# Conditioning products on four column strips and later in the order, the inverse spread in one pass, the key weight transposed on TensorE

## The chip, the cores and the metric

The kernel runs on one core of one Trainium2 chip. The metric is device time in microseconds (us) of one execution; lower is better. Before the change the median of three runs is 879.48 us (878.06 to 879.95).

## What is computed

The reference is one block of an adaptively conditioned transformer: a linear attention and a gated feed-forward part with a Hadamard transform, both on layer-normalised input that is scaled and shifted by a projection of a conditioning vector. Cut to what matters:

```python
# x (4, 512, 512), c (4, 512), wmod (512, 6*512), q_w, k_w, v_w, o_w (512, 512)
mod = (silu(c) @ wmod).reshape(4, 6, 1, -1)
sa, ca, ga, sb, cb, gb = (mod[:, i] for i in range(6))
ga = (2 * (ga >= 0) - 1) * maximum(abs(ga), 0.25)      # gb in the same way
h = layernorm(x) * (1 + ca) + sa
q, k, v = heads(h @ q_w.T + q_b), heads(h @ k_w.T + k_b), heads(h @ v_w.T + v_b)
qp, kp = elu(q) + 1, elu(k) + 1                        # 16 heads of 32
kv = einsum('bhsd,bhse->bhde', kp, v)
z = einsum('bhsd,bhd->bhs', qp, kp.sum(axis=2))
attn = einsum('bhsd,bhde->bhse', qp, kv) / (z + 1e-6)
x = x + ga * (merge_heads(attn) @ o_w.T + o_b)
h = layernorm(x) * (1 + cb) + sb
x = x + gb * (fwht(silu(h @ W1.T) * (h @ W3.T)) @ W2.T)   # W1, W3 (2048, 512)
```

## The kernel before

Everything is written out by hand, instruction by instruction, for five engines; semaphores carry each dependence, and each engine runs its list strictly in the written order. SyncE (SP) issues every DMA, on one queue. A float32 product is made of three products of halves ("hi" and "lo", `three`, lines 531 to 535), so each weight and each activation is split: ScalarE (ACT) rounds it to `hi`, VectorE (DVE) or GpSimd (POOL) subtracts to get `lo`.

**The order by batch.** TensorE (PE) goes through the four batches b. For each it makes four K tiles, four V tiles and four Q tiles (`project_tile`, 12 products of 128x512 each), the product of keys and values (`key_values`), and the output tiles of the batch before (kind "o"). Between them stand, for batch b - 1, the normaliser z and four `attend` steps, one after the last K tile and one after each of the first three V tiles. An `attend` first spreads the reciprocal of z (16 heads) over 128 partitions, by two products with the 0/1 table `spread_r` on 16 partitions (lines 613 and 614, for the hi and the lo half), then makes the three products of the attention.

**The feed-forward weight W2** is transformed in eight chunks of 64 columns on the way: chunk n is loaded (SP, line 394), transposed (DVE, 1031) and split (ACT 847, DVE 1037), multiplied by a Hadamard matrix on PE (`hadamard(n)`, 644 to 651), scaled (ACT, 854), put through four butterfly steps (351) and stored (SP, 398). The buffer `c_tr` is one: chunk n + 1 is transposed into it only when chunk n's store has landed (line 1030). PE takes `hadamard(2b)` after the second Q tile of batch b and `hadamard(2b + 1)` after the first K tile of batch b + 1.

**The conditioning** needs six sections of 512 columns of `wmod`. Sections 0 and 1 (shift and scale ahead of the attention) come first: `mod_rows` (661) makes 4x512 rows by four float32 products with the 4-column stationary `cT`, ACT copies them and eight small transposes turn them into columns `modc`. Sections 2 and 5 (the gates) are `mod_rows` too, at b = 0 after the K tiles (700) and after the second V tile (706); DVE's `gate` makes five steps on each. Sections 3 and 4 are `mod_columns` (653, 16 products with `wmod` as the stationary and 4 columns moving), at b = 0 in the output stage (727) and at b = 1 after the first K tile (693). All four go through the one buffer `wmx`, so a section is loaded when the one before was used (SP, 453 to 461).

**The weights** q, k, v, o are loaded as 32x32 blocks (`load_weight`, 16 DMAs of 64 KB each in pieces of 128 bytes), transposed inside the blocks by DVE (1021), rounded by ACT (860) and subtracted by DVE or POOL (1025, 1386).

Where the first K tiles are handed on, DVE waits for three things (lines 1170 to 1172):

```python
dve.wait_ge(ld_kb, 16)
dve.wait_ge(ld_vb, 16)
dve.wait_ge(mask_ready, 1)
```

After the batches the feed-forward part runs, 64 rounds of products that the change does not touch.

Of the kernel before, what the change touches and what calls it, by code (L numbers as in the profile page):

```python
# [47 lines left out]
def build(nc, x, q_w, q_b, k_w, k_b, v_w, v_b, o_w, o_b, W1, W2, W3, c, wmod, out):  # L48
# [5 lines left out]
    with ctx:  # L54
# [60 lines left out]
        wtr = put("wtr", [P, KT, D], F32, r_a + KT * TILE)  # L115

# [14 lines left out]
        ga_bc = new("ga_bc", [P, 2, D])  # L131
# [19 lines left out]
        inv_hi = new("inv_hi", [NH, S], F32R)  # L151
        r_inv = region(TILE)
        inv32 = put("inv32", [NH, S], F32, r_inv)
        inv_lo = put("inv_lo", [NH, S], F32R, r_inv)
        spread_r = new("spread_r", [NH, KT, P], F32R)
        spread32 = put("spread32", [NH, KT, P], F32, r_c)
# [4 lines left out]
        cT = new("cT", [P, KT * NB])  # L161
# [35 lines left out]
        kv_bank = bank[4:8]  # L197
        gate_ps, up_ps = pj
# [17 lines left out]
        mod_ps, mod_ready, g_step, wm_used = sem("mod_ps"), sem("mod_ready"), sem("g_step"), sem("wm_used")  # L216
# [87 lines left out]
        raw_of = {KW: raw0, VW: raw1, QW: raw0, OW: raw0}  # L304

        raw_slot = {KW: (0, 1), VW: (1, 1), QW: (0, 2), OW: (0, 3)}
# [66 lines left out]
        def _(sp):  # L373
# [67 lines left out]
            load_weight(KW)  # L441
# [5 lines left out]
            sp.wait_ge(w_tr, KT)  # L447
# [17 lines left out]
            sp.wait_ge(st_g, 16)  # L465
            load_ga(0)
            load_ga(1)
            for b in range(NB):
# [25 lines left out]
                if b == 0:  # L494
                    sp.wait_ge(wmx_used, 4)
                for t in range(TT):
# [33 lines left out]
        def _(pe):  # L530
# [62 lines left out]
            def normaliser(b):  # L593

                pe.wait_ge(st_split, b + 1)
                if b == 0:
                    pe.wait_ge(mod_ready, 3)
# [6 lines left out]
            def attend(b, g):  # L604
# [8 lines left out]
                nc.tensor.matmul(zi[:, :], spread_r[:, g, :], inv_hi[:, :], start=True, stop=False)  # L613
                nc.tensor.matmul(zi[:, :], spread_r[:, g, :], inv_lo[:, :], start=False, stop=True)
# [3 lines left out]
            def key_values(b):  # L618
# [5 lines left out]
                if b >= 1:  # L624
                    pe.wait_ge(st_step, 3 * KT * b)
                    pe.wait_ge(val_dve, dve_at[("a", b - 1, KT - 1)] + 1)
                else:
                    pe.wait_ge(v_ones, 1)
                    pe.wait_ge(g_step, 7)
# [23 lines left out]
            def mod_columns(w, o, s):  # L653

                for m in range(KT):
                    for k in range(KT):
                        mm = nc.tensor.matmul(o[:, (s * KT + m) * NB:(s * KT + m + 1) * NB], w[:, k, m * P:(m + 1) * P],
                                              cT[:, k * NB:(k + 1) * NB], start=(k == 0), stop=(k == KT - 1))
                return mm

            def mod_rows(w, o, loads=None):

                for k in range(KT):
                    if loads:
                        pe.wait_ge(loads[k], 16)
                    mm = nc.tensor.matmul(o[0:NB, :], cT[:, k * NB:(k + 1) * NB], w[:, k, :], start=(k == 0), stop=(k == KT - 1))  # L666
                return mm

# [9 lines left out]

            for i in range(2):
                pe.wait_ge(mod_row, i + 1)  # L680
                for m in range(KT):
                    n = (i * KT + m) * NB
                    mm = nc.tensor.transpose(bank[5][:, n:n + NB], gr[:, i, m * P:(m + 1) * P], ident[0:NB, 0:NB])
            mm.then_inc(wm_used, 1)
            transposes("h", 0, xa)

            for b in range(NB):
                if b >= 1:
                    normaliser(b - 1)
                for t in range(TT):  # L690
                    project_tile("k", b, t)
                    if t == 0 and b == 1:
                        pe.wait_ge(ld_wmx, 64)
                        mod_columns(wmx, ab, 0).then_inc(wmx_used, 1)
                    if t == 0 and b >= 1:
                        hadamard(2 * b - 1)
                if b >= 1:
                    attend(b - 1, 0)
                if b == 0:
# [17 lines left out]
                for t in range(TT):  # L717
# [8 lines left out]
                    if b == 0 and t == 0:  # L726
                        pe.wait_ge(ld_wmx, 48)
                        pe.wait_ge(st_step, 3 * KT)
                        mod_columns(wmx, zb, 0).then_inc(wmx_used, 1)
# [52 lines left out]
        def _(act):  # L782
# [56 lines left out]
            def inverse_hi(b):  # L839
# [3 lines left out]
                nc.scalar.activation(inv_hi[:, :], inv32[:, :], ACT.Copy).then_inc(inv_hi_done, 1)  # L843
# [14 lines left out]
            def weight_to_hi(i, kt):  # L858
                act.wait_ge(w_tr, KT * i + kt + 1)
# [10 lines left out]
            nc.scalar.activation(cT[:, :], bank[4][:, 0:KT * NB], ACT.Silu).then_inc(cT_ready, 1)  # L870
            act.wait_ge(cT_ready, 1)
            for i in range(2):
                act.wait_ge(wm_used, i + 1)
                nc.scalar.activation(gr[:, i, :], pj[i][0:NB, :], ACT.Copy).then_inc(mod_row, 1)
            weight_to_hi(KW, 0)
            act.wait_ge(mod_ready, 2)
            for kt in range(KT):
                modulate("h", 0, range(kt, kt + 1))
                if kt + 1 < KT:
                    weight_to_hi(KW, kt + 1)  # L880
            for b in range(NB):
                if b >= 1:
                    normaliser_epsilon(b - 1)
                for t in range(TT):
                    if t == 1 and b >= 1:
                        inverse_hi(b - 1)
                    feature_exp(("k", b, t))
# [8 lines left out]
                for t in range(TT):  # L896
                    if b >= 1:
                        to_hi(("a", b - 1, t))
                    if t == 0:
                        to_hi(("k", b, TT - 1))  # L900
                    value_hi(b, t)
# [17 lines left out]
                if b + 1 < NB:  # L919
                    modulate("h", b + 1)  # L920
# [55 lines left out]
        def _(dve):  # L976
# [39 lines left out]
            def weight_transpose(i, kt):  # L1016
                n, loads = raw_slot[i]
                dve.wait_ge(ld_raw[n][kt], 16 * NQ * loads)
                if i >= 1:
# [481 lines left out]
```

## Time and profile before

| | us |
|---|---|
| median of 3 runs | 879.48 |
| lowest and highest | 878.06, 879.95 |
| span of the profiled execution, first to last instruction | 877.0 |
| median less that span: what lies around it | 2.5 |
| PE busy | 824.5 (94%) |
| DVE busy | 476.1 (54%) |
| ACT busy | 276.0 (31%) |
| POOL busy | 402.1 (46%) |
| feed-forward part, from the first product (331.32) to the end | 545.7 |

The rows further down are copied from the profile of one execution. Times are us from the span's start. A row of a timeline has the start, the duration, the engine, the line of the kernel, the operation, what it writes and reads, the count of records merged, and in brackets how long the engine had been idle before it and what ended that. A product in the rows overlaps the next, so the distance of two starts tells what one costs, not its duration. The granted clock of TensorE is given as a share of 2.4 GHz: 1.00 is 2.4 and 0.50 is 1.2 GHz.

### The profile page before, as it was taken

The numbers are of one execution on the slowest core, as the hardware profiler recorded it, in microseconds if no ns is written. First come the engines' busy times: TensorE is split into PE (matmuls) and PEld (weight loads), VectorE is DVE, ScalarE is ACT, GpSimd is POOL, SyncE is SP. The second block draws the span as 40 slices with busy tenths as digits, with TensorE's granted clock in tenths as the row PEclk, the third lists the DMA queues.
The fourth block names the chain that finished last, engine by engine and source line by source line (L and its number), as shares of the span: only waits on it lengthen the run. The fifth ranks groups of instructions, "written<-read, shape, count | busy, mean of one in ns | idle before, by whom it ended". The sixth has DMA issues, their size and how long they took to land.

```text
span 877.0 us, 10733 instructions
## 1 busy us (share of the span) xinstructions
PE 824.5 (94%) x3597; PEld 648.7 (74%) x3597; DVE 476.1 (54%) x685; ACT 276.0 (31%) x437; POOL 402.1 (46%) x295
## 2 busy tenths in 40 slices
PE   6869799899899788999999999999999999999997
PEld 2438578678678566878888888888888888888885
DVE  5539777887887987644433433433433433433333
ACT  3525456356356244332212212212212211212111
POOL 2331672972972774664343343343343343343232
PEclk9889699999999898999999999999999999999999
DMA  7856522332255435510210200200210210000112
GB/s 202 164 127 121 151 76 39 88 113 53 42 135 128 152 109 150 132 31 1 56 16 1 58 16 0 57 15 0 56 16 0 56 16 0 24 0 0 49 49 96
DMA packets 172476, 56.87 MB, mean 65 GB/s; under 512 B 155148, under 2 KB 155152, under 8 KB 172440
## 3 DMA queue, kind: packets, MB, share of 16 engines
q1 hardware_dynamic: 172440, 56.42, 26.6%
q8 instruction: 19, 0.31, 0.1%
q14 instruction: 17, 0.14, 0.1%
HBM read 43.79 MB, written 12.60 MB: 64 GB/s over the span
## 4 chain that ended last, share of the span: by engine, by line
PE 77%; DVE 11%; SPq 5%; issue 3%; ACT 2%; POOL 1%; DMA 1%; POOLq 0%; DVEq 0%; ACTq 0%
PE bank L533 24%; PE bank L534 24%; PE bank L535 24%; SPq L378 4%; DVE c_tr L351 3%; DVE c_pp L351 3%; PE bank L637 1%; SPq L394 1%; DVE xt L360 1%; PE bank L613 1%; DVE xa L1003 1%; DVE ot L1118 1%; PE bank L666 1%; DMA wmx<-in_L_wmod_dram 1%; POOL h_lo L1382 1%
## 5 line engine op out<-in xcount | busy, mean ns | idle before, releaser
L367 POOL TENSOR_TENSOR x1res<-x1res,ot 128x512 f32<-128x512 f32 x126 | 163.1, 1294 | 197.7 <-DVE ot L1300 187.5
L533 PE MATMUL bank<-h_hi,f_hi 128*128 128x512 f32 x512 | 202.6, 396 | 5.3 <-DVE ot L1118 2.9
L535 PE MATMUL bank<-h_hi,f_lo 128*128 128x512 f32 x512 | 201.9, 394 | 0.0
L534 PE MATMUL bank<-h_lo,f_hi 128*128 128x512 f32 x512 | 201.6, 394 | 0.0
L1300 DVE TENSOR_TENSOR ot<-bank,gb_bc 128x512 f32<-128x512 f32 x128 | 87.9, 691 | 97.2 <-POOL x1res L367 59.4
L1314 DVE TENSOR_TENSOR hid<-bank,gate 128x512 f32<-128x512 f32 x64 | 44.2, 691 | 167.7 <-PE bank L535 166.9
L533 PEld LDWEIGHTS bank<-h_hi,f_hi 128*128 128x128 f32 x512 | 96.7, 189 | 29.0 <-DVE ot L1118 3.3
L535 PEld LDWEIGHTS bank<-h_hi,f_lo 128*128 128x128 f32 x512 | 96.7, 189 | 21.9
L534 PEld LDWEIGHTS bank<-h_lo,f_hi 128*128 128x128 f32 x512 | 96.8, 189 | 21.6
L952 ACT ACTIVATE gate<-bank 128x512 f32<-128x512 f32 x64 | 38.2, 597 | 231.0 <-PE bank L535 231.0
L533 PE MATMUL bank<-f_hi,hd_hi 128*128 128x512 f32 x256 | 100.0, 391 | 0.0
L535 PE MATMUL bank<-f_hi,hd_lo 128*128 128x512 f32 x256 | 99.8, 390 | 0.0
L534 PE MATMUL bank<-f_lo,hd_hi 128*128 128x512 f32 x256 | 99.7, 389 | 0.0
L956 ACT ACTIVATE hd_hi<-hid 128x512 fp32r<-128x512 f32 x64 | 40.5, 632 | 182.0 <-DVE hid L1314 182.0
L1366 POOL TENSOR_TENSOR f_lo<-ftr,f_hi 128x1024 fp32r<-128x1024 f32 x15 | 36.4, 2428 | 107.0 <-ACT f_hi L864 107.0
L1316 DVE TENSOR_TENSOR hd_lo<-hid,hd_hi 128x512 fp32r<-128x512 f32 x64 | 46.0, 719 | 44.7 <-ACT hd_hi L956 44.7
L1382 POOL TENSOR_TENSOR h_lo<-val,h_hi 128x512 fp32r<-128x512 f32 x32 | 45.3, 1430 | 29.6 <-ACT h_hi L789 29.2
L533 PE MATMUL bank<-w_hi,h_hi 128*128 128x512 f32 x128 | 52.4, 409 | 4.3 <-DVE lin L1045 3.0
L534 PEld LDWEIGHTS bank<-f_lo,hd_hi 128*128 128x128 f32 x256 | 48.1, 188 | 10.1
L533 PEld LDWEIGHTS bank<-f_hi,hd_hi 128*128 128x128 f32 x256 | 48.1, 188 | 10.1
L535 PEld LDWEIGHTS bank<-f_hi,hd_lo 128*128 128x128 f32 x256 | 48.0, 188 | 10.1
L534 PE MATMUL bank<-w_lo,h_hi 128*128 128x512 f32 x128 | 51.6, 403 | 0.0
(154 smaller groups left out, 1271.2 us busy)
## 6 DMA issues: line engine op xcount, KB each, us to landing
fraw<-in_L_ffn_W_dram SPq DMA_DIRECT2D x256, 32.0 KB, 1.9
wmx<-in_L_wmod_dram SPq DMA_DIRECT2D x4, 1024.0 KB, 5.2
c_raw<-in_L_ffn_W_dram SPq DMA_DIRECT2D x64, 64.0 KB, 2.6
w_hadamard_scratch<-c_tr SPq DMA_DIRECT2D x8, 512.0 KB, 3.9
xt<-_attn_hidden_states_dram SPq DMA_DIRECT2D x16, 256.0 KB, 2.8
x_scratch<-xt SPq DMA_DIRECT2D x16, 256.0 KB, 3.2
x1res<-x_scratch SPq DMA_DIRECT2D x4, 1024.0 KB, 6.8
f2raw<-w_hadamard_scratch SPq DMA_DIRECT2D x8, 512.0 KB, 3.7
```

The source lines that it names most:

```text
L351: eng.tensor_tensor(o[:, :, u, :], a[:, :, 0, :], a[:, :, 1, :], (ALU.add, ALU.subtract)[u]).then_inc(chunk_step, 1)
L367: eng.tensor_tensor(xr, xr, ot[:, t % 2, :], ALU.add).then_inc(added, 1)
L533: nc.tensor.matmul(o, l_hi, r_hi, start=first, stop=False)
L534: nc.tensor.matmul(o, l_hi, r_lo, start=False, stop=False)
L535: return nc.tensor.matmul(o, l_lo, r_hi, start=False, stop=last)
L952: nc.scalar.activation(gate32[:, :], gate_ps[:, :], ACT.Silu).then_inc(gate_used, 1)
L956: nc.scalar.activation(hd_hi[:, i, :], hid32[:, :], ACT.Copy).then_inc(hid_hi, 1)
L1300: nc.vector.tensor_tensor(ot[:, t % 2, :], out_ps[t][:, :], gb_bc[:, b, :], ALU.mult).then_inc(contrib, 1)
L1314: nc.vector.tensor_tensor(hid32[:, :], up_ps[:, :], gate32[:, :], ALU.mult).then_inc(up_used, 1)
L1316: nc.vector.tensor_tensor(hd_lo[:, i, :], hid32[:, :], hd_hi[:, i, :].bitcast(F32), ALU.subtract).then_inc(hid_lo, 1)
L1366: nc.gpsimd.tensor_tensor((f1_lo, f3_lo)[which][par][:, :, :], ftr[:, :, :], (f1_hi, f3_hi)[which][par][:, :, :].bitcast(F32), ALU.subtrac ...
L1382: nc.gpsimd.tensor_tensor(lo, val_tile(key), hi.bitcast(F32), ALU.subtract).then_inc(split_lo, 1)
```

## The change

Four parts, all ahead of the feed-forward part.

1. **Column strips.** `cT` becomes 128 x 4 x 32 (four columns used, the others zero). `mod_rows` writes the four products of a section into four strips of 32 partitions of the bank instead of adding them up in one. The sum over the strips is made afterwards with a 0/1 table `sel`: `mod_columns` (now from the copied rows, 4 products of 4 columns for each section) or `mod_sum` (one product of 512 columns). All six sections now go this way; the 32 products of the old `mod_columns` are gone.
2. **Order.** Section 2's rows go from behind the K tiles to behind the second V tile of b = 0, its sum behind the fourth. Section 5's rows go from behind the second V tile into the output stage of b = 0, its sum one step later, and `gate(1)` on DVE behind the transposes of the output weight. Sections 3 and 4 are both made at b = 1 behind the second K tile, their columns behind the third; section 4 has a buffer of its own (`wmx2`). On SP the output weight is loaded ahead of section 3, and the broadcast of the gate (`load_ga`) goes behind chunk 2. DVE's waits for `ld_vb` and `mask_ready` go to the first `key_value_state`.
3. **Spread in one pass.** hi and lo of the reciprocal stand at partitions 0 to 15 and 32 to 47 of one tile `inv_r` of 128 partitions (zeros elsewhere), and `spread_r` has 128 partitions, so one product does for both.
4. **Key weight.** Loaded in rows, by 4 DMAs of 256 KB in pieces of 512 bytes, transposed by 16 TensorE transposes, and rounded and subtracted by DVE straight from PSUM.

```diff
@@ sync
-            load_weight(KW)
+            for k in range(KT):
+                sp.dma_start(raw0[:, :, k * P:(k + 1) * P],
+                             k_w[:, k * P:(k + 1) * P].rearrange("(o p) i -> p o i", p=P)).then_inc(ld_k[k], 16)
...
-            sp.wait_ge(w_tr, KT)
+            sp.wait_ge(k_tr, KT)
             load_weight(QW)
...
             load_chunk(1)
+            sp.wait_ge(w_tr, 2 * KT)
+            load_weight(OW)
             sp.wait_ge(wmx_used, 2)
             sp.dma_start(wmx[:, :, :], wmod_of(3)).then_inc(ld_wmx, 16)
             sp.wait_ge(w_tr, 3 * KT)
-            load_weight(OW)
-            sp.wait_ge(wmx_used, 3)
-            sp.dma_start(wmx[:, :, :], wmod_of(4)).then_inc(ld_wmx, 16)
+            sp.dma_start(wmx2[:, :, :], wmod_of(4)).then_inc(ld_wmx2, 16)
             sp.wait_ge(g_step, 10)
             sp.dma_start(g_dram, gr[:, :, :]).then_inc(st_g, 16)
             store_chunk(0)
@@ tensor
-                nc.tensor.matmul(zi[:, :], spread_r[:, g, :], inv_hi[:, :], start=True, stop=False)
-                nc.tensor.matmul(zi[:, :], spread_r[:, g, :], inv_lo[:, :], start=False, stop=True)
+                nc.tensor.matmul(zi[:, :], spread_r[:, g, :], inv_r[:, :], start=True, stop=True)
...
-                    mm = nc.tensor.matmul(o[0:NB, :], cT[:, k * NB:(k + 1) * NB], w[:, k, :], start=(k == 0), stop=(k == KT - 1))
+                    mm = nc.tensor.matmul(o[Q32 * k:Q32 * k + Q32, :], cT[:, k, :], w[:, k, :], start=True, stop=True)
...
+            def mod_columns(rows, o, at):
+                for m in range(KT):
+                    mm = nc.tensor.matmul(o[:, at + m * NB:at + (m + 1) * NB], rows[:, m * P:(m + 1) * P], sel[:, :], start=True, stop=True)
+            def mod_sum(rows, o):
+                return nc.tensor.matmul(o[0:NB, :], sel[:, :], rows, start=True, stop=True)
+            def key_weight(kt):
+                pe.wait_ge(ld_k[kt], 16)
...
+                for o in range(KT):
+                    mm = nc.tensor.transpose(k_bank[kt][:, o * P:(o + 1) * P], raw0[:, o, kt * P:(kt + 1) * P], ident[:, :])
+                mm.then_inc(k_tr, 1)
...
-                    if t == 0 and b == 1:
-                        pe.wait_ge(ld_wmx, 64)
-                        mod_columns(wmx, ab, 0).then_inc(wmx_used, 1)
                     if t == 0 and b >= 1:
                         hadamard(2 * b - 1)
+                    if t == 1 and b == 1:
+                        pe.wait_ge(ld_wmx, 48)
+                        mod_rows(wmx, kv_bank[1]).then_inc(wmx_used, 1)
+                        pe.wait_ge(ld_wmx2, 16)
+                        pe.wait_ge(g_step, 7)
+                        mod_rows(wmx2, kv_bank[0]).then_inc(wmx_used, 1)
+                    if t == 2 and b == 1:
+                        for i in range(2):
+                            pe.wait_ge(mod_row, 5 + i)
+                            mm = mod_columns(mrx[:, i, :], ab, i * KT * NB)
...
-                if b == 0:
-                    pe.wait_ge(ld_wmx, 16)
-                    mod_rows(wmx, zb).then_inc(wmx_used, 1)
...
                     if b == 0 and t == 1:
-                        pe.wait_ge(ld_wmx, 32)
-                        mod_rows(wmx, ab).then_inc(wmx_used, 1)
+                        pe.wait_ge(ld_wmx, 16)
+                        mod_rows(wmx, zb).then_inc(wmx_used, 1)
+                    if b == 0 and t == 3:
+                        pe.wait_ge(mod_row, 3)
+                        mod_sum(mrx[:, 0, :], kv_bank[0]).then_inc(g_ps, 1)
@@ vector
+            def key_weight(kt):
+                dve.wait_ge(k_tr, kt + 1)
+                nc.vector.tensor_copy(w_hi[KW][:, kt, :], ps).then_inc(w_hi_done, 1)
+                dve.wait_ge(w_hi_done, kt + 1)
+                nc.vector.tensor_tensor(w_lo[KW][:, kt, :], ps, w_hi[KW][:, kt, :].bitcast(F32), ALU.subtract).then_inc(w_ready, 1)
...
-            dve.wait_ge(ld_vb, 16)
-            dve.wait_ge(mask_ready, 1)
...
+                    if t == 1 and b == 0:
+                        dve.wait_ge(g_ps, 2)
+                        gate(1, kv_bank[0][0:NB, :], 5)
```

How the lists of instructions move, at the three places the prediction speaks of (line numbers of the changed kernel are some 10 higher on SP and PE and some 50 higher on DVE).

TensorE, from the first conditioning products to the first K product; before (`wm` holds sections 0 and 1, `gr` the copied rows, `xa` the normalised input) and after (`mr` the copied rows, `raw` the key weight):

```order
L666 MATMUL bank<-wm_73,cT 4x512 x4
L666 MATMUL bank<-wm_74,cT 4x512 x4
L683 MATMUL bank<-ident,gr 128x4 x8
L571 MATMUL bank<-ident,xa 128x128 x16
L533 MATMUL bank<-w_hi_49,h_hi 128x512
```

```order
L666 MATMUL bank<-wm_73,cT 32x512 x4
L666 MATMUL bank<-wm_74,cT 32x512 x4
L582 MATMUL bank<-ident,xa 128x128 x8
L672 MATMUL bank<-sel,mr 128x4 x8
L582 MATMUL bank<-ident,xa 128x128 x4
L684 MATMUL bank<-ident,raw_86 128x128 x4
L582 MATMUL bank<-ident,xa 128x128 x4
L684 MATMUL bank<-ident,raw_86 128x128 x12
L544 MATMUL bank<-w_hi_49,h_hi 128x512
```

The first half of the input's transposes now stands ahead of the columns, and 16 transposes of the key weight stand ahead of the first K product.

VectorE, output stage of batch 0, from the second butterfly step of chunk 0 to the split of chunk 1; before (`wtr<-raw` is the output weight, `c_tr<-c_raw` the transposition of chunk 1) and after (`gs`, `gr` are the five steps of `gate(1)`):

```order
L351 TENSOR_TENSOR c_tr<-c_pp 128x4x128 x2
L1138 COPY modc<-bank 128x16
L1021 STREAM_TRANSPOSE wtr<-raw_86 128x512 x2
L351 TENSOR_TENSOR c_pp<-c_tr 128x2x256 x2
L351 TENSOR_TENSOR c_tr<-c_pp 128x512 x2
L1021 STREAM_TRANSPOSE wtr<-raw_86 128x512 x2
L1031 STREAM_TRANSPOSE c_tr<-c_raw 128x1024
```

```order
L359 TENSOR_TENSOR c_tr<-c_pp 128x4x128 x2
L1068 STREAM_TRANSPOSE wtr<-raw_86 128x512 x2
L359 TENSOR_TENSOR c_pp<-c_tr 128x2x256 x2
L359 TENSOR_TENSOR c_tr<-c_pp 128x512 x2
L1068 STREAM_TRANSPOSE wtr<-raw_86 128x512 x2
L1181 TENSOR_SCALAR gs<-bank 4x512
L1182 COPY gr<-bank 4x512
L1184 TENSOR_SCALAR gs<-gs 4x512
L1186 SCALAR_TENSOR_TENSOR gr<-gr 4x512
L1188 SCALAR_TENSOR_TENSOR gr<-gr,gs 4x512
L1086 STREAM_TRANSPOSE c_tr<-c_raw 128x1024
```

`gate(1)` now stands behind the last transposes of the output weight, where the old order had it in the V stage.

SyncE's queue, from the first load of chunk 1 to the load of chunk 2; before and after (`g_scratch<-gr` stores the gates, `w_hadamard_scratch<-c_tr` stores chunk 0):

```order
L394 DMA c_raw<-in_L_ffn_W_dram 32x16x32 x8
L457 DMA wmx<-in_L_wmod_dram 128x4x512
L378 DMA raw_86<-in_L_attn_o_w_dram 32x16x32 x16
L461 DMA wmx<-in_L_wmod_dram 128x4x512
L463 DMA g_scratch<-gr 4x1024
L398 DMA w_hadamard_scratch<-c_tr 128x16x64
L416 DMA ga_bc<-g_scratch 128x512 x2
L384 DMA xa<-in_L_attn_hidden_states_dram 128x4x512
```

```order
L402 DMA c_raw<-in_L_ffn_W_dram 32x16x32 x8
L386 DMA raw_86<-in_L_attn_o_w_dram 32x16x32 x16
L469 DMA wmx<-in_L_wmod_dram 128x4x512
L471 DMA wmx_88<-in_L_wmod_dram 128x4x512
L473 DMA g_scratch<-gr 4x1024
L406 DMA w_hadamard_scratch<-c_tr 128x16x64
L392 DMA xa<-in_L_attn_hidden_states_dram 128x4x512
```

The store of chunk 0 still stands behind the store of the gates, which waits for both gates; that second gate is now a later one.

## Rows read from the trace of the kernel before

**Rows 1.** What TensorE waited for in 0 to 130 us: total, times, longest

```profile
PE bank L666 <- DMA wmx<-in_L_wmod_dram: 7.5, 1, 7.5
PE bank L650 <- DVE c_lo L1037: 5.2, 1, 5.2
```

**Rows 2.** Timeline of TensorE, start to the third V tile of batch 0

```profile
17.58 1.09 PE L571 MATMUL bank<-ident,xa 128*128 128x128 f32 x8 [1.53 <-DVE xa L1003]
...
27.60 0.40 PE L533 MATMUL bank<-w_hi,h_hi 128*128 128x512 f32 x1
...
30.12 0.39 PE L535 MATMUL bank<-w_hi,h_lo 128*128 128x512 f32 x1
33.54 0.79 PE L533 MATMUL bank<-w_hi,h_hi 128*128 128x512 f32 x1 [3.03 <-DVE lin L1045]
...
40.74 3.60 PE L666 MATMUL bank<-wmx,cT 128*4 128x512 f32 x8
...
57.52 5.18 PE L666 MATMUL bank<-wmx,cT 128*4 128x512 f32 x8 [7.50 <-DMA wmx<-in_L_wmod_dram]
```

**Rows 3.** Timeline of VectorE, the key weight to the last split of the value weight

```profile
15.01 0.71 DVE L1021 STREAM_TRANSPOSE wtr<-raw 128x512 f32<-128x512 f32 x1 [3.18 <-DMA raw<-in_L_attn_k_w_dram]
...
32.80 0.69 DVE L1045 TENSOR_TENSOR lin<-bank,kb_bc 128x512 f32<-128x512 f32 x1 [7.42 <-DMA vb_bc<-in_L_attn_v_b_dram]
...
43.74 1.46 DVE L1025 TENSOR_TENSOR w_lo<-wtr,w_hi 128x512 fp32r<-128x512 f32 x2
```

**Rows 4.** Timeline of ScalarE, the first modulated tile

```profile
18.34 0.78 ACT L799 ACTIVATE val<-bank,modc 128x512 f32<-128x512 f32 x1 [1.95 <-PE bank L571]
```

**Rows 5.** Timeline of GpSimd, the reciprocal deviation and the last split of the input

```profile
11.92 1.02 POOL L1376 TENSOR_TENSOR rstd<-ve,mhalf 128x4 f32<-128x4 f32 x1 [6.94 <-DVE ve L999]
...
25.40 1.28 POOL L1382 TENSOR_TENSOR h_lo<-val,h_hi 128x512 fp32r<-128x512 f32 x1 [0.57 <-ACT h_hi L789]
```

**Rows 6.** DMA issues of SyncE: the key weight, chunk 0, its store

```profile
7.48 11.48 SPq L378 DMA_DIRECT2D raw<-in_L_attn_k_w_dram  x16
...
44.35 7.50 SPq L394 DMA_DIRECT2D c_raw<-in_L_ffn_W_dram  x8
...
99.09 0.40 SPq L398 DMA_DIRECT2D w_hadamard_scratch<-c_tr  x1
```

**Rows 7.** Timeline of TensorE, the two Hadamard products and the second columns

```profile
74.49 0.39 PE L650 MATMUL bank<-c_hi,had_r 128*128 128x512 f32 x1
...
98.56 3.94 PE L657 MATMUL bank<-cT,wmx 128*128 128x4 f32 x32
107.69 0.79 PE L650 MATMUL bank<-c_hi,had_r 128*128 128x512 f32 x1 [5.19 <-DVE c_lo L1037]
```

**Rows 8.** Timeline of VectorE, a gate, the output weight, the transposition of chunk 1

```profile
68.09 0.64 DVE L1124 TENSOR_SCALAR gs<-bank 4x512 f32<-4x512 f32 x1
...
70.29 0.68 DVE L1131 SCALAR_TENSOR_TENSOR gr<-gr,gs 4x512 f32<-4x512 f32 x1
...
98.98 1.29 DVE L1021 STREAM_TRANSPOSE wtr<-raw 128x512 f32<-128x512 f32 x2
104.05 1.25 DVE L1031 STREAM_TRANSPOSE c_tr<-c_raw 128x1024 f32<-128x1024 f32 x1 [3.77 <-DMA w_hadamard_scratch<-c_tr]
```

**Rows 9.** Timeline of TensorE, one attend step between two tiles of batch 1

```profile
118.65 0.39 PE L535 MATMUL bank<-w_hi,h_lo 128*128 128x512 f32 x1
118.97 0.49 PE L613 MATMUL bank<-inv_hi,spread_r 16*128 16x512 f32 x1
119.31 0.39 PE L614 MATMUL bank<-inv_lo,spread_r 16*128 16x512 f32 x1
119.63 0.50 PE L533 MATMUL bank<-qp_hi,st_hi 128*128 128x512 f32 x1
...
120.42 0.40 PE L533 MATMUL bank<-w_hi,h_hi 128*128 128x512 f32 x1
```

**Rows 10.** Busy time by engine, then granted clock, DMA share, GB/s: 58 to 60 us

```profile
58.00:60.00 2.00, 2.00 (x3) 0.26 (x2) 0.00 (x0) 0.00 (x0) 0.00 (x0) 0.50 0.00 0
```

More of the change, by code:

```diff
@@ L115, in build @@
         wtr = put("wtr", [P, KT, D], F32, r_a + KT * TILE)
+        wmx2 = put("wmx2", [P, KT, D], F32, r_a)
         SW = KT * (P + NH)
@@ L197, in build @@
         kv_bank = bank[4:8]
+        k_bank = [bank[6], bank[7], bank[4], bank[5]]
         gate_ps, up_ps = pj
@@ L215, in build @@
         cT_ps_ready, cT_ready = sem("cT_ps_ready"), sem("cT_ready")
-        mod_ps, mod_ready, g_step, wm_used = sem("mod_ps"), sem("mod_ready"), sem("g_step"), sem("wm_used")
+        mod_ready, g_step, wm_used = sem("mod_ready"), sem("g_step"), sem("wm_used")
+        g_ps, col_ps, sel_ready, cT_zero = sem("g_ps"), sem("col_ps"), sem("sel_ready"), sem("cT_zero")
+        k_tr, ld_k = sem("k_tr"), [sem(f"ld_k{k}") for k in range(KT)]
+        ld_wmx2 = sem("ld_wmx2")
         wmx_used, mod_row = sem("wmx_used"), sem("mod_row")
@@ L677, in _ @@
                 mod_rows(wm[i], pj[i], ld_wm[i]).then_inc(wm_used, 1)
+            transposes("h", 0, xa, range(2))
+            pe.wait_ge(sel_ready, 1)
             for i in range(2):
                 pe.wait_ge(mod_row, i + 1)
-                for m in range(KT):
-                    n = (i * KT + m) * NB
-                    mm = nc.tensor.transpose(bank[5][:, n:n + NB], gr[:, i, m * P:(m + 1) * P], ident[0:NB, 0:NB])
+                mm = mod_columns(mr[:, i, :], bank[5], i * KT * NB)
             mm.then_inc(wm_used, 1)
-            transposes("h", 0, xa)
+            transposes("h", 0, xa, range(2, 3))
+            key_weight(0)
+            transposes("h", 0, xa, range(3, 4))
+            for kt in range(1, KT):
+                key_weight(kt)
             for b in range(NB):
@@ L842, in inverse_hi @@
                     act.wait_ge(att_full, KT * b)
-                nc.scalar.activation(inv_hi[:, :], inv32[:, :], ACT.Copy).then_inc(inv_hi_done, 1)
+                else:
+                    act.wait_ge(spread_ready, 1)
+                nc.scalar.activation(inv_hi, inv32[:, :], ACT.Copy).then_inc(inv_hi_done, 1)
             def chunk_to_hi(n):
@@ L869, in _ @@
             nc.scalar.activation(qb_neg[:, :], qb_ps, ACT.Copy, scale=-1.0)
-            nc.scalar.activation(cT[:, :], bank[4][:, 0:KT * NB], ACT.Silu).then_inc(cT_ready, 1)
+            act.wait_ge(cT_zero, 1)
+            nc.scalar.activation(cT[:, :, 0:NB], bank[4][:, 0:KT * NB].rearrange("p (k b) -> p k b", b=NB), ACT.Silu).then_inc(cT_ready, 1)
             act.wait_ge(cT_ready, 1)
@@ L873, in _, with mod_to_rows @@
                 act.wait_ge(wm_used, i + 1)
-                nc.scalar.activation(gr[:, i, :], pj[i][0:NB, :], ACT.Copy).then_inc(mod_row, 1)
-            weight_to_hi(KW, 0)
+                nc.scalar.activation(mr[:, i, :], pj[i][:, :], ACT.Copy).then_inc(mod_row, 1)
+            def mod_to_rows(ps, i):
+                nc.scalar.activation(mrx[:, i, :], ps[:, :], ACT.Copy).then_inc(mod_row, 1)
             act.wait_ge(mod_ready, 2)
[L877 to L880, printed above, removed]
+            modulate("h", 0)
             for b in range(NB):
@@ L886, in _ @@
                         inverse_hi(b - 1)
+                    if t == 2 and b == 1:
+                        act.wait_ge(wmx_used, 3)
+                        mod_to_rows(kv_bank[1], 0)
+                        act.wait_ge(wmx_used, 4)
+                        mod_to_rows(kv_bank[0], 1)
                     feature_exp(("k", b, t))
@@ L900, in _ @@
                         to_hi(("k", b, TT - 1))
+                    if b == 0 and t == 2:
+                        act.wait_ge(wmx_used, 1)
+                        mod_to_rows(zb, 0)
                     value_hi(b, t)
@@ L919, in _ @@
                 if b + 1 < NB:
-                    modulate("h", b + 1)
+                    modulate("h", b + 1, range(2))
+                    if b == 0:
+                        act.wait_ge(wmx_used, 2)
+                        mod_to_rows(ab, 1)
+                    modulate("h", b + 1, range(2, KT))
                     if b == 0:
@@ L1091, in key_value_state @@
                     dve.wait_ge(ksum_zero, 1)
+                    dve.wait_ge(ld_vb, 16)
+                    dve.wait_ge(mask_ready, 1)
                 for g in range(KT):
@@ L1209, in _ @@
                         chunk_transpose(2 * b)
-                        if b == 0:
-                            dve.wait_ge(wmx_used, 2)
-                            gate(1, ab[0:NB, :], 5)
+                    if t == 3 and b == 0:
+                        dve.wait_ge(g_ps, 1)
+                        gate(0, kv_bank[0][0:NB, :], 0)
                 n = b + 1
```

96 lines of the change are left out of this document (51 added, 45 removed).

## The prediction

> **What bounds the kernel now.** I read TensorE's waits first, because it is busy 94% of the span and only two stretches of the first 130 us show it idle for long: 7.5 us for the second load of `wmx` and 5.2 us for `c_lo` [rows 1]. Then I followed its timeline from the start to the two Hadamard products at the turn from batch 0 to batch 1, which I call mark B (`hadamard(0)`, 74.49) and mark C (`hadamard(1)`, 107.69) [rows 7]. Up to B the path is TensorE with its stalls: a wait of 3.03 us ahead of the third K tile, row products of section 2 (3.53 us, from 40.74 to the next product at 44.27), the 7.5 us, and row products of section 5 (5.18 us) [rows 2]. From B to C it is not TensorE but DVE and the DMA: chunk 0's butterflies, its store, then the transposition of chunk 1, for which DVE sits idle 3.77 us [rows 8]. Behind C the batches are bound by TensorE again; the feed-forward part only begins later or earlier.
>
> All sums are made against the profiled execution, span 877.0; the median of the runs is 2.5 us above that.
>
> **Start to B.** *Input.* DVE no longer waits for the key weight at 15.01, so the normalisation follows the reciprocal deviation (11.92 + 1.02 = 12.94) at once and is done near 14.9. TensorE then makes eight transposes (1.09 us [rows 2]) and eight column products. Sixteen column products took 3.94 us [rows 7], so eight cost 2.0 and end near 18.1; DVE copies them and the first modulated tile starts at 18.4, against 18.34 before [rows 4]. Nothing is won up to here.
>
> *Key weight.* The loads cost SP 4 issues in place of 16, which took 11.48 us [rows 6]; I take 8 us off the queue for all that follows. DVE's part is, for each of four blocks, a copy and a subtraction out of PSUM at 0.69 like the bias step at 32.80 [rows 3], 1.38 us the pair. ACT frees a bank of the input at 18.4 + 0.78; the next four transposes of the input and the first four of the weight (0.55 to 0.7 each group, by the eight in 1.09) end at 20.6, and DVE's four pairs at 26.1. GpSimd's last split of the input ended at 26.7 [rows 5] and now has no weight work of ACT ahead of it. So the first K tile ends near 26.8, some 0.8 us sooner.
>
> *The wait for `ld_vb`.* DVE sat 7.42 us at 32.80 and held TensorE 3.03 us [rows 2, 3]. This wait goes; what is late next is the split of the value weight. DVE took 12.4 us from that bias step to the last such split (32.80 to 45.2 [rows 3]), at ACT's and TensorE's pace, and this chain stays: it now runs from 26.8 to 39.1. A tile costs 2.75 us (27.60 to the last of twelve starts at 30.12 plus 0.23 [rows 2]). The first V tile, held by that chain, ends at 39.85, the second at 42.6.
>
> *The rows.* Call r what one section's row products cost. Behind the second V tile stand r, two V tiles (5.5), one sum product (a quarter of 3.60, with the change of shape 1.0), and two Q tiles (5.5): B at 54.6 + r. TensorE waits 2 us for the value weight there and may run low for a while; 12 products at twice 0.23 would cost 2.8, none costs nothing, and I take 0.6. So B comes at 55.2 + r, **19.3 - r earlier**. What hides the loads: chunk 0 is issued 7 to 8 us earlier, so by about 44.5 and landed by 48, against a need at 49; without that cover the Hadamard product would wait for it.
>
> **B to C.** These 33.2 us are paced by DVE. One thing is added: `gate(1)` now follows the last transposes of the output weight (98.98 + 1.2 = 100.2) and takes 2.9 us (68.09 to 70.97 [rows 8]), up to 4 where GpSimd works beside it. SP's store of chunk 0 is queued behind the store of the gates, which waits for this gate. So the store, issued at 99.09 before [rows 6], goes out at 103.7 to 104.8 on the same clock, and the transposition of chunk 1, which followed it by 4.96 us, comes that much later: **5.2 us lost** (4.6 to 5.8). DVE's idle time of 3.77 us covers the gate itself, not what waits behind it. The columns that cost 3.94 us at 98.56 stood in TensorE's own wait for C; taking them away there wins nothing.
>
> **Behind C.** Two sections' rows and their eight column products now stand among the K tiles of batch 1, on the path: **2r + 2.1 lost**.
>
> **The spread.** One `attend` takes from 118.65 + 0.23 to 120.42, which is 1.54 us for five products; five at 0.23 would be 1.15. The gaps are 0.32 to 0.34 wherever the shape of the stationary changes between 16 and 128 partitions [rows 9]. Four products of full height cost 0.92, so 0.62 us less. Twelve `attend`s stand in stretches where TensorE was not waiting: 7.4. The last four run beside DVE's work on the last chunk; they are worth nothing to 2.5, and I take 0.2, as a wait of that kind decides there. **7.6 won.** Copies of ACT and the waits of POOL at `spread_ready` and `cT_zero` I cost at nothing: POOL sat idle 6.94 us ahead of 11.92 [rows 5], which holds the larger memsets.
>
> **The sum:** 19.3 - r - 5.2 - 2r - 2.1 + 7.6 = 19.6 - 3r.
>
> **What r is.** No row has products on four strips. The bounds are the rows as they are, 3.5 us (nothing overlaps), and a quarter of it, 0.9 (all four at once). The row at 40.74 shows eight records for four products: two records for each, 0.45 apart [rows 2]. Two records of one strip must follow each other, while the second of one strip and the first of the next could run together: five steps in place of eight, 5 x 0.44 = 2.2. I take that, as TensorE's rows start in the written order throughout. Gain 19.6 - 6.6 = 13.0, so 879.5 - 13.0 = **866.5 us**.
>
> The rule that would give another r: the Trainium skill, *TensorE: Matmul & The Clock Gate*, Part 3, has products on different column strips start 4 ns apart, and states 2.38 times for three strips. No row here shows it. My estimate from that page's span is one product's time, 0.9, and a gain of 16.9.
>
> **The rivals.**
>
> *1. The strips run fully side by side.* r = 0.95: one product's 0.9 and the change of shape. Gain 16.8: 862.7. For it: every product has its own strip and its own rows of the bank. Against: the pairs of records above. This is what the page's rule would do.
>
> *2. The strips don't overlap; the change does not do what it says there.* r = 3.5, the gain falls to 9.1: 870.4. For it: every product in rows 2 and 9 starts only when the one before has streamed, and the stationary is now 32 columns wide where it had 4.
>
> *3. What is won up to B is given back at the chunk.* The 1 MB load of section 4 goes out just ahead of the store of chunk 0, at 100.2, and the store queues behind its transfer, or GpSimd's subtractions stretch the gate's three last steps. If the store lands 10 us late in place of 5.2, the gain is 8.2: 871.3. For it: DVE waits for this landing already [rows 8]. It decides from about 13 us more than I took, where nothing would be left.
>
> *4. Slower: the strips leave TensorE at the low level.* At 57.52 the rows of section 5 began after 7.5 us of idling and took 5.18; from 58 to 60 the granted clock was 0.50, 1.2 GHz [rows 2, 10]. If the strips and the small column products don't bring it up, r is near 6.8 (eight records at 0.85), and a tile behind each of two such places costs 2.8 more: 19.6 - 20.4 - 5.6 = -6.4, that is 885.9. The sign turns at r = 6.5 alone. Against: at 40.74 the same rows ran at full rate, 0.45 a record, behind warm tiles.
>
> **How the numbers follow.** Forecast (r between 1.5 and 3, the other terms within 3 us) 0.50; rival 1 0.18; rival 2 0.18; rival 3 0.08; rival 4 0.04; the last 0.02 for no change. The forecast's own range is 862 to 871. To keep 8 in 10, I go to the full overlap with 3 us in hand on the other terms, 860, and to rival 2 or 3 with 3 us against me, 874. Faster by over 0.2% (1.8 us, about what a measurement of this kernel can tell from no change): 0.93. Within it: 0.02, the last case. Slower: 0.05, rival 4 and rival 3 at its worst (0.01).
>
> **What would show it.** In the changed kernel: `hadamard(0)` starts near 57 and `hadamard(1)` near 95; the wait ahead of the latter is longer than 5.2 us, near 14, and is still put to `c_lo`; chunk 0's store goes out just behind `gate(1)`; the row products of a section in strips take 2.2 us from the first start to the next product; an `attend` takes 0.92; the feed-forward part starts near 318 in place of 331. I am wrong if the store of chunk 0 isn't behind the gate, if the first V tile waits for something other than its weight, or if the row products cost under 1.2 or over 3.

## The result, and the profile after

The changed kernel takes **866.16 us** (median of 4 runs, 863.93 to 867.85) against 879.32 in the same comparison: ratio 0.984, 95% interval 0.9824 to 0.9855. The forecast was 866.5, range 860 to 874. The total came out, but not by its working: one term of it was wrong by more than a factor of two, and other misses of nearly the same size and the other sign made up for it.

The profiled execution is the slowest of the four (867.85, span 866.1). A second profile of the same kernel, taken with the experiments as their control, is of an execution of 865.52, span 863.8; both are used below. What lies around the span is about 1.75 us here. The 2.5 us given for it before the change are that and some 0.8 us more, by which the execution profiled there was faster than the median.

From the page, the span, and busy time by engine (share, count):

```profile
span 866.1 us, 10691 instructions
PE 806.7 (93%) x3577; PEld 643.3 (74%) x3577; DVE 474.6 (55%) x686; ACT 276.2 (32%) x437; POOL 404.4 (47%) x301
```

What TensorE waited for in 0 to 130 us (total, times, longest), the view of [rows 1]:

```profile
PE bank L658 <- DVE c_lo L1092: 13.4, 1, 13.4
...
PE bank L544 <- DVE w_lo L1080: 2.2, 1, 2.2
...
PE bank L622 <- DVE modc L1193: 1.7, 1, 1.7
```

The waits for `wmx` (7.5) and for the key bias step (3.0) are gone. `c_lo` has grown from 5.2 to 13.4, as announced. The last line is new and stood in no step of the prediction: the first `attend` waits until VectorE has copied the columns of sections 3 and 4 (`modc`).

TensorE's timeline of the changed kernel, answering to [rows 2, 7, 9]:

```profile
26.52 0.50 PE L544 MATMUL bank<-w_hi,h_hi 128*128 128x512 f32 x1 [0.35 <-DVE w_lo L1076]
...
39.30 0.50 PE L544 MATMUL bank<-w_hi,h_hi 128*128 128x512 f32 x1 [2.24 <-DVE w_lo L1080]
...
45.26 1.07 PE L666 MATMUL bank<-wmx,cT 128*32 128x512 f32 x8
46.26 0.50 PE L544 MATMUL bank<-w_hi,h_hi 128*128 128x512 f32 x1
...
58.46 0.39 PE L658 MATMUL bank<-c_hi,had_r 128*128 128x512 f32 x1
...
96.53 0.80 PE L658 MATMUL bank<-c_hi,had_r 128*128 128x512 f32 x1 [13.43 <-DVE c_lo L1092]
...
102.66 1.92 PE L666 MATMUL bank<-wmx,cT 128*32 128x512 f32 x16
104.51 0.50 PE L544 MATMUL bank<-w_hi,h_hi 128*128 128x512 f32 x1
...
107.37 1.85 PE L672 MATMUL bank<-sel,mrx 128*128 128x4 f32 x16
...
113.79 0.47 PE L622 MATMUL bank<-inv_r,spread_r 128*128 128x512 f32 x1 [1.71 <-DVE modc L1193]
...
117.56 0.39 PE L622 MATMUL bank<-inv_r,spread_r 128*128 128x512 f32 x1
117.79 0.39 PE L544 MATMUL bank<-qp_hi,st_hi 128*128 128x512 f32 x1
```

Read the starts: a section's eight records fill 45.26 to 46.26, so r, the time of one section's rows, is 1.00; the two sections at 102.66 fill 1.85 us up to the next product at 104.51, 0.93 each. The spread now costs 0.23 (117.56 to 117.79).

VectorE at the turn to batch 1, `gate(1)` and the transposition of chunk 1, answering to [rows 8]:

```profile
84.18 0.64 DVE L1181 TENSOR_SCALAR gs<-bank 4x512 f32<-4x512 f32 x1
...
85.86 1.74 DVE L1186 SCALAR_TENSOR_TENSOR gr<-gr 4x512 f32<-4x512 f32 x1
87.64 0.68 DVE L1188 SCALAR_TENSOR_TENSOR gr<-gr,gs 4x512 f32<-4x512 f32 x1
92.88 1.25 DVE L1086 STREAM_TRANSPOSE c_tr<-c_raw 128x1024 f32<-128x1024 f32 x1 [4.57 <-DMA w_hadamard_scratch<-c_tr]
```

SyncE's issues around it, and chunk 0's load, answering to [rows 6]:

```profile
40.38 7.37 SPq L402 DMA_DIRECT2D c_raw<-in_L_ffn_W_dram  x8
...
84.27 0.38 SPq L471 DMA_DIRECT2D wmx<-in_L_wmod_dram  x1
88.34 0.29 SPq L473 DMA_DIRECT2D g_scratch<-gr  x1
88.67 0.39 SPq L406 DMA_DIRECT2D w_hadamard_scratch<-c_tr  x1
```

The gate ends at 88.32, its store goes out at 88.34, chunk 0's store at 88.67, and DVE stands idle 4.57 us for the landing. That is the predicted queue. (The forecast's 103.7 to 104.8 for the store held 0.6 us between the gate's end and the store's issue; it is 0.35.)

The four stretches of the prediction in us, against the profile of before (its marks: 74.49, 107.69, first `attend` 118.97, span 877.0):

| stretch | forecast | my terms with r = 1.0 | profile after | second profile |
|---|---|---|---|---|
| start to `hadamard(0)` | -17.1 | -18.3 | -16.0 | -17.2 |
| `hadamard(0)` to `hadamard(1)` | +5.2 | +5.2 | +4.9 | +4.9 |
| `hadamard(1)` to the first `attend` | +6.5 | +4.1 | +6.0 | +5.6 |
| first `attend` to the end | -7.6 | -7.6 | -5.7 | -6.6 |
| sum | -13.0 | -16.6 | -10.9 | -13.2 |

The second column is what the prediction would have said had it known r: 862.9. Against it the chip gives 3.4 us less in the second profile.

### The profile page after: what moved, and what is told of

It reads as the page before. It is cut to its first block, busy times and chain, and to the rows that moved or that the text cites. A ratio compares the mean times of both kernels' runs of the same rounds, so it can differ in the third digit from the quotient of the medians.

```text
span 866.1 us, 10691 instructions
## 1 busy us (share of the span) xinstructions
PE 806.7 (93%) x3577; PEld 643.3 (74%) x3577; DVE 474.6 (55%) x686; ACT 276.2 (32%) x437; POOL 404.4 (47%) x301
## 4 chain that ended last, share of the span: by engine, by line
PE 76%; DVE 15%; issue 3%; ACT 3%; POOL 2%; DMA 1%; SPq 0%; POOLq 0%; DVEq 0%; ACTq 0%
PE bank L544 24%; PE bank L546 24%; PE bank L545 24%; DVE c_tr L359 3%; DVE c_pp L359 3%; DVE val L1114 2%; PE bank L645 1%; DVE xa L1050 1%; DMA xa<-_attn_hidden_states_dram 1%; DVE ot L1175 1%; PE bank L582 1%; POOL h_lo L1442 1%; DVE xt L368 1%; DVE stats L1037 1%; DMA w_hadamard_scratch<-c_tr 0%
## 5 line engine op out<-in xcount | busy, mean ns | idle before, releaser
L375 POOL TENSOR_TENSOR x1res<-x1res,ot 128x512 f32<-128x512 f32 x126 | 163.2, 1295 | 197.6 <-DVE ot L1353 187.4
L546 PE MATMUL bank<-w_hi,h_lo 128*128 128x512 f32 x128 | 51.1, 399 | 0.0
```

The lines of the kernel that those rows point to most:

```text
L375: eng.tensor_tensor(xr, xr, ot[:, t % 2, :], ALU.add).then_inc(added, 1)
L546: return nc.tensor.matmul(o, l_lo, r_hi, start=False, stop=last)
```

## The experiments

Each ran beside the kernel before on one chip, and is given as a ratio to it. The control and the first three ran together (before: 879.64 there), the last four on another chip (before: 881.22); between the two, only ratios are compared. A difference of two ratios is uncertain by about 0.003, some 2.5 us. The control is the changed kernel itself.

> The changed kernel again, as the yardstick for the runs beside it. Theory and rival alike: 866 us, hadamard(0) near 58.5, hadamard(1) near 96.5 with a wait of 13.4 us put to c_lo.

Measured: 866.14 us, ratio 0.985 (0.9832 to 0.9868). In its profile, the second one of above, `hadamard(0)` starts at 57.33 and `hadamard(1)` at 95.42 behind a wait of 13.8 us.

**The store ahead of the gates' store.** It then stands ahead of section 4's load too, the one other issue in between.

```diff
             load_weight(OW)
...
+            store_chunk(0)
...
             sp.dma_start(g_dram, gr[:, :, :]).then_inc(st_g, 16)
-            store_chunk(0)
```

> The store of chunk 0 goes ahead of the load of section 4 and of the store of the gates on SyncE's queue; nothing else moves. Theory (the queue position behind gate(1) costs the 4.9 us by which the stretch from hadamard(0) to hadamard(1) grew): the store goes out at 83.1 in place of 88.7, lands by 88, the transposition of chunk 1 follows gate(1) at 88.4 in place of 92.9, the wait ahead of hadamard(1) shrinks from 13.4 to 9 us, and the time falls by 4.5 to some 861.5 us. Rival (the gate on DVE or the shared DMA engines decide, not the place in the queue): the transposition comes at 91 or later and the time falls by less than 2 us.

Measured: 861.79 us, ratio 0.9789 (0.977 to 0.9807), 4.35 us below the control. SyncE's issues, and then VectorE around the end of the gate:

```profile
83.37 0.40 SPq L406 DMA_DIRECT2D w_hadamard_scratch<-c_tr  x1
84.58 0.37 SPq L472 DMA_DIRECT2D wmx<-in_L_wmod_dram  x1
88.66 0.29 SPq L474 DMA_DIRECT2D g_scratch<-gr  x1
```

```profile
87.95 0.68 DVE L1188 SCALAR_TENSOR_TENSOR gr<-gr,gs 4x512 f32<-4x512 f32 x1
88.56 1.23 DVE L1086 STREAM_TRANSPOSE c_tr<-c_raw 128x1024 f32<-128x1024 f32 x1
```

The transposition follows the gate with no idle time. From `hadamard(0)` to `hadamard(1)` it is 33.41 us, against 38.09 in the control and 33.20 before the change, and the wait ahead of `hadamard(1)` is 9.1. So of the 4.9 us lost there 4.7 are the store's place in the queue, and the gate itself, 4.1 us long, leaves 0.2 on this stretch.

**The first attend without its wait.** The columns of sections 3 and 4 go into another bank, so that only the second `attend` must wait for them.

```diff
+                if b == 0 and g == 1:
...
-                            mm = mod_columns(mrx[:, i, :], ab, i * KT * NB)
+                            mm = mod_columns(mrx[:, i, :], kv_bank[1], i * KT * NB)
```

> The columns of sections 3 and 4 are written to the bank of the second attend step, and the wait for mod_ready goes from the first attend step to the second. Theory (the first attend of batch 0 waits 1.7 us for DVE to copy the columns, a new wait that the prediction left out): that wait is gone and the time falls by 1.7 to some 864.4 us. Rival (the wait only takes the place of another, for the reciprocal's split or the first value tile): it shows up again at the next step and the time stays within 0.5 us of 866.

Measured: 865.09 us, ratio 0.9829 (0.9813 to 0.9844): 1.05 below the control, a little less than expected and within the uncertainty of none. The mechanism does show. All that TensorE waited for in 60 to 130 us:

```profile
PE bank L659 <- DVE c_lo L1093: 13.4, 1, 13.4
PE bank L582 <- ACT val L832: 3.5, 2, 2.8
```

The 1.7 us for `modc` are gone, and `hadamard(1)` to `hadamard(2)` is 35.51 us in place of 37.05.

**Both.**

> Both edits together. Theory: the two waits lie one behind the other on TensorE's path, so the savings add to 6.2 us, some 860 us. Rival (the earlier start at hadamard(1) is given back in batch 1, where DVE decides): no better than the better of the two alone.

Measured: **860.94 us**, ratio 0.9783 (0.9764 to 0.9802), 5.2 us below the control and the lowest median here. The two stretches are 33.40 and 34.56, together 7.2 us shorter than in the control. In the profile 1.9 of these are given back between `hadamard(2)` and the feed-forward part: 187.4 us there, 185.6 in the control, and 185.3 to 186.5 in the three other profiles with the change and none or one of the repairs. By the times the two repairs are only 0.85 us better than the store alone, within the uncertainty: that they add is not shown, and the rival, by which the second brings nothing, stays open.

**One strip in place of four.**

```diff
-    mm = nc.tensor.matmul(o[Q32 * k:Q32 * k + Q32, :], cT[:, k, :], w[:, k, :], start=True, stop=True)
+    mm = nc.tensor.matmul(o[0:Q32, :], cT[:, k, :], w[:, k, :], start=(k == 0), stop=(k == KT - 1))
```

> The changed kernel with the four row products of a section added up one behind the other in one strip of 32 columns, as the kernel before added them up, everything else as changed. Theory: the strips are worth 2.5 us per section (3.5 as in the kernel before, against 1.0 in the changed one), at three places on TensorE's path: section 2 ahead of hadamard(0), sections 3 and 4 behind hadamard(1); sections 0 and 1 wait for their loads anyway. So hadamard(0) 2.5 us later, hadamard(1) 2.5 later, the first attend of batch 1 7.5 later: +7.5 us, 873.6. Rival: two of the three stand in front of waits that swallow them (the wait for the value weight, the wait for the columns at the first attend): at most +5, 871. Second rival: the time of four products was never the issue and r stays near 1 also in one strip: 866.

Measured: 877.41 us, ratio 0.9948 (0.9928 to 0.9968): 0.0098 above the control's ratio, some 8.6 us. The theory's 7.5 is inside the uncertainty; that two of the three places are hidden (5 at most) is not borne out. TensorE's timeline behind `hadamard(1)`, then its windows (busy time of each engine, granted clock, DMA share, GB/s):

```profile
106.02 7.05 PE L666 MATMUL bank<-wmx,cT 128*32 128x512 f32 x16
113.00 0.50 PE L544 MATMUL bank<-w_hi,h_hi 128*128 128x512 f32 x1
...
115.95 1.94 PE L672 MATMUL bank<-sel,mrx 32*128 32x4 f32 x16
...
123.99 0.47 PE L622 MATMUL bank<-inv_r,spread_r 128*128 128x512 f32 x1 [1.71 <-DVE modc L1193]
```

```profile
116.00:120.00 4.00, 4.00 (x25) 3.56 (x25) 1.89 (x3) 1.78 (x3) 1.26 (x2) 0.88 0.15 46
120.00:124.00 4.00, 2.29 (x7) 1.31 (x5) 1.61 (x5) 0.85 (x2) 1.26 (x2) 0.69 0.99 267
```

By the starts sixteen records fill 6.98 us in one strip and 1.85 in four. The stationary is 32 columns wide in both, so it is the strips and not the width. From `hadamard(1)` to the first `attend` it is 24.64 us against 16.92 in the control. Of the 7.7 more, 5.1 are the rows; nearly all the rest goes with the granted clock: some 1.5 behind the columns, where it is 0.88 and then 0.69 in the windows shown and 1.00 in the control, and 0.9 ahead of the rows, where it stayed at 0.50 longer behind the wait for `c_lo`.

**The spread in two passes.**

```diff
-                nc.tensor.matmul(zi[:, :], spread_r[:, g, :], inv_r[:, :], start=True, stop=True)
+                nc.tensor.matmul(zi[:, :], spread_r[0:NH, g, :], inv_hi, start=True, stop=False)
+                nc.tensor.matmul(zi[:, :], spread_r[0:NH, g, :], inv_lo0[:, :], start=False, stop=True)
```

> The changed kernel with the inverse spread in two passes on 16 partitions again, as before the change. Theory: an attend goes from 0.92 back to 1.54 us; twelve of sixteen stand in stretches where TensorE doesn't wait, but about three V stages in the changed kernel show a new wait of 0.5 to 0.6 us on VectorE or ScalarE, which swallows part of it: +5.5 to +6.5, 872. Rival: all twelve count, +7.4, 873.5. Second rival: VectorE decides the batches now and little is lost: +3 or less, 869.

Measured: 875.42 us (874.0 to 879.22, 7 runs, none of them between 875.5 and 878.5), ratio 0.9939 (0.9919 to 0.996): 0.0089 above the control's, some 7.8 us. That is nearer to the rival's 7.4, by which all twelve count, but the theory's 5.5 to 6.5 is within the uncertainty, so the two are not told apart; a loss of 3 or less is out. Its profile is of an execution of 879.0, 3.6 above the median; in the feed-forward part, which the edit leaves alone, it spends 2.7 us more than the control (548.5 for 545.8). From the first `attend` to `hadamard(7)` it takes 197.33 us against 189.12 in the control, 8.2 more. Of these 1.5 are not the spread's: TensorE's timeline behind the same wait of 1.71 us, and its window:

```profile
114.51 0.46 PE L624 MATMUL bank<-inv_r,spread_r 16*128 16x512 f32 x1 [1.71 <-DVE modc L1196]
...
116.90 0.63 PE L548 MATMUL bank<-w_hi,h_lo 128*128 128x512 f32 x1
117.33 0.63 PE L546 MATMUL bank<-w_hi,h_hi 128*128 128x512 f32 x1
...
120.36 0.49 PE L624 MATMUL bank<-inv_r,spread_r 16*128 16x512 f32 x1
```

```profile
116.00:120.00 4.00, 4.00 (x12) 3.16 (x11) 1.29 (x2) 1.83 (x3) 2.46 (x3) 0.60 0.25 97
```

The products stand 0.43 apart, at a granted clock of 0.60, so the first `attend` and tile take 5.85 us where before the change they took 4.31. Without that, 6.7 us are left for the spread.

**The key weight as before.** Sixteen loads, VectorE's transposes and ScalarE's rounding again.

```diff
-            for k in range(KT):
-                sp.dma_start(raw0[:, :, k * P:(k + 1) * P],
...
+            load_weight(KW)
...
-            for kt in range(KT):
-                key_weight(kt)
+            for kt in range(1, KT):
+                weight_transpose(KW, kt)
+                weight_to_lo(KW, kt - 1)
+            weight_to_lo(KW, KT - 1)
```

> The changed kernel with the key weight loaded in 16 pieces, transposed on VectorE and rounded on ScalarE, as before the change; everything else as changed. Theory: SyncE's queue for all that follows the key weight is some 4 to 8 us later (16 issues in 11.5 us against 4 in 3.8), the first K tile comes some 1 us later, chunk 0 lands after TensorE wants it: hadamard(0) 1.5 to 3 later and the end with it, 868 to 869. Rival: the second and third Q tiles hide it and nothing is lost, 866. Second rival: the value weight's chain and the whole queue shift through to hadamard(0), +6 or more, 872.

Measured: 872.32 us, ratio 0.99 (0.9876 to 0.9923), some 4.4 us above the control: between the theory and its second rival. SyncE's issues, then TensorE's timeline:

```profile
7.93 11.00 SPq L386 DMA_DIRECT2D raw<-in_L_attn_k_w_dram  x16
...
30.72 14.59 SPq L386 DMA_DIRECT2D raw<-in_L_attn_q_w_dram  x16
...
45.89 7.09 SPq L402 DMA_DIRECT2D c_raw<-in_L_ffn_W_dram  x8
```

```profile
17.00 1.10 PE L580 MATMUL bank<-ident,xa 128*128 128x128 f32 x8 [2.50 <-DVE xa L1048]
...
61.16 0.50 PE L656 MATMUL bank<-c_hi,had_r 128*128 128x512 f32 x1 [0.95 <-DVE c_lo L1090]
```

The query weight goes out at 30.72 against 24.98 in the control, chunk 0 at 45.89 against 39.67, and now TensorE does wait for it, 0.95 us, as the theory had it. What the theory had too small: VectorE's first transposition waits for the key weight ahead of the normalisation, so the input reaches TensorE at 17.00 against 15.00. `hadamard(0)` comes at 61.16, against 57.33 to 58.78 in the six profiles that have the change unaltered up to there. Its granted clock stayed at 1.00 behind the wait for the value weight, where the control's fell to 0.50 and cost an estimated 1.3 us, as told below, so at equal clocks the loss would be that much larger.

**The old kernel with one wait moved.**

```diff
+                    dve.wait_ge(ld_vb, 16)
+                    dve.wait_ge(mask_ready, 1)
...
-            dve.wait_ge(ld_vb, 16)
-            dve.wait_ge(mask_ready, 1)
```

> The kernel before, with one thing moved: VectorE's wait for the value bias and the mask stands ahead of the first use of them, behind the key bias step, as in the changed kernel. Theory: the 3.03 us that TensorE waited ahead of the third K tile go, but the second load of wmx still lands when SyncE's queue lets it (65.0), so the wait of 7.5 us ahead of section 5 grows by as much and hadamard(0) stays near 74.5: within 1 us of 879.5. Rival: the wait of 3.03 us was a loss of its own: 876.5.

Measured: 880.68 us, ratio 1.0006 (0.9986 to 1.0027). What TensorE waited for in 0 to 130 us:

```profile
PE bank L666 <- DMA wmx<-in_L_wmod_dram: 11.3, 2, 6.7
PE bank L650 <- DVE c_lo L1037: 4.5, 1, 4.5
```

The wait of 3.03 us [rows 2] is gone, but the waits for `wmx` have grown from 7.5 to 11.3. It is not the wait ahead of section 5 that grew, as the theory had it: that is 6.7, and a new one of 4.6 stands ahead of section 2. The time stays within 1 us all the same. A wait taken away upstream of a later load is not time won.

## Why the prediction came out, point by point

- **What bounds it.** Held. TensorE paces up to `hadamard(0)`, VectorE and the store up to `hadamard(1)`, TensorE behind it. The wait at `hadamard(1)` was announced as near 14 us, put to `c_lo`: 13.4 and 13.8.
- **What r is: the step that failed.** "Two records of one strip must follow each other, while the second of one strip and the first of the next could run together: five steps in place of eight" gave 2.2. It is 0.93 to 1.00, under the 1.2 below which the prediction called itself wrong: all four strips run side by side, and rival 1 (0.95) had the mechanism. In the trace behind the row at 45.26 the first records of the four strips start within 0.02 us of one another, and the second ones together 0.45 us later. I had read the starts of products that used the same columns of the array [rows 2, 9] as a rule for products that don't. By the Trainium skill, *TensorE: Matmul & The Clock Gate*, Part 3, products on such strips start about 4 ns apart; here it is about 7 ns, and the estimate of 0.9 made from that page of the Trainium skill is close to the measured 0.93 to 1.00. The same page of the Trainium skill states 2.38 times for three strips; here four give 6.98 / 1.85 = 3.8.
- **Start to `hadamard(0)`.** With r = 1.0 my terms give 56.2; the six profiles show 57.33 to 58.78. The term that misses in most of them is the low clock behind TensorE's wait for the value weight, sized at 0.6 between bounds of 0 and 2.8. From 39.30 to 45.26 there stand 18 products, which took 5.96 us, and 5.74 in the second profile. The profile of the first attend without its wait has the same 18 behind a wait of 2.23 us at a granted clock of 1.00, and there they took 4.48. So the low clock cost 1.5 and 1.3 us. The windows of the profile after, then the one where the clock stayed up, with its rows:

```profile
39.00:41.00 2.00, 1.71 (x5) 1.28 (x6) 1.88 (x3) 0.85 (x2) 1.07 (x1) 0.74 0.84 130
41.00:43.00 2.00, 2.00 (x6) 1.52 (x6) 0.82 (x2) 1.12 (x2) 0.71 (x2) 0.50 0.95 224
43.00:45.00 2.00, 2.00 (x10) 1.54 (x8) 1.84 (x3) 0.72 (x2) 0.80 (x2) 0.91 1.06 337
```

```profile
41.00:43.00 2.00, 2.00 (x11) 1.59 (x10) 1.16 (x1) 0.81 (x2) 0.71 (x2) 1.00 0.78 247
```

```profile
39.70 0.51 PE L544 MATMUL bank<-w_hi,h_hi 128*128 128x512 f32 x1 [2.23 <-DVE w_lo L1081]
...
44.18 1.07 PE L667 MATMUL bank<-wmx,cT 128*32 128x512 f32 x8
```

  After 2.24 us of idling the granted clock was 0.50 (1.2 GHz) from 41 to 43. The wait itself was forecast well: 2.24 for 2.0, for the weight and not for `ld_vb`. The chain on VectorE behind the first K tile, put at 26.8, began at 27.59, with the transposes ahead of it at a granted clock of 0.50 from 20 to 22 us; in the second profile, with 1.00 there, it began at 26.65. Chunk 0 went out 4 us sooner, not 7 to 8: the later loads on the queue took longer to issue than before. It was enough.
- **The store behind the gate.** Held, 4.9 for 5.2. Moving the store ahead, and nothing else, returns 4.7 of it.
- **Behind `hadamard(1)`.** 5.6 to 6.0 for 6.5, but for another reason: rows and columns cost 1.85 + 1.70 in place of 6.5, and a wait of 1.7 that I had not seen, the first `attend` for `modc`, fills most of the gap. I had followed the columns on TensorE and not to who waits for their copy.
- **The spread.** 5.7 to 6.6 won for 7.6. The price of an `attend` was right (0.92); that every one of twelve counts in full was not. With TensorE faster, VectorE is late at some of them. The second profile, what TensorE waited for in 100 to 340 us, shows two waits that the kernel before has not:

```profile
PE bank L544 <- DVE v L1120: 1.7, 2, 1.1
...
PE bank L622 <- DVE val L1138: 1.1, 2, 0.6
```

- **The sum.** r was 1.2 too large, three times over: 3.6 us. The clock behind the wait, the wait for `modc` and the waits of 100 to 340 us were left out or too small; the stretches that they stand in miss by 1.1, 1.5 and 1.0 us between the second column of the table and the second profile, less 0.3 at the store: 3.4 net. These have the other sign and nearly the same sum, so 866.5 met 866.16 by cancelling, which is luck. Against rival 1's own time, 862.7, the same misses stand uncovered.
- **Rivals 2, 3 and 4** did not occur. One strip in place of four shows what rival 2 would have cost (its ratio of 0.9948 makes 874.9 of the 879.5, where the rival had 870.4), and a little of rival 4: its granted clock fell to 0.69 behind such rows. Of rival 3 the gate's longest step did stretch, to 1.74 us, but the store of chunk 0 was landed within 4.2 us of its issue (88.67 to 92.88), sooner than the 4.96 before.

What stays open: what the new order alone is worth. The three parts undone singly cost some 8.6, 7.8 and 4.4 us, together more than the 13 us that all four win, and the two repairs bring back 5.2; these need not add up, and the order without the other parts was not tried. Nor is it settled why the same wait of 1.71 us is followed by a low clock in the two-pass kernel and not in the control, or the wait of 2.23 to 2.25 us ahead of the value weight in six profiles and not in two (the first attend without its wait, the key weight as before).

## What to carry to other kernels

When a step is moved on an engine, look at the DMA queue that waits for its result: a 4.1 us gate cost 0.2 us where it ran and 4.7 us through a store that stood behind its own store for no reason of data. Take out a wait only after asking what the next load is paced by; and whoever speeds up the bounding engine should price the waits that open behind it, and the clock behind an idle gap as well: here 2.24 us of idling were followed by 1.5 us lost at the low clock, and in two other profiles the same gap by none. A total that comes out is no proof of its terms: mark the stretches beforehand and compare them singly.

## What the runs showed of the hardware

Four float32 products with 32-column stationaries, each on its own strip and its own 32 partitions of one bank, took 0.93 to 1.00 us together, where one strip took 3.5: nearly the price of one. One product of full height for the spread cost 0.23 where two on 16 partitions cost 0.66 [rows 9]. Behind equal waits of TensorE, 2.23 and 2.24 us, the granted clock was 1.00 in one profile and 0.50 in another.
